# Value weight loaded in three tiles, and normalised rows turned ahead of the key tiles

### What does this kernel compute?

```python
hidden = jnp.concatenate([context, latents], axis=1)   # latents = layernorm(x)
q = (latents @ Wq.T).reshape(b, q_len, H, HD)           # 8 batches, 128 + 128 rows of 512
k = (hidden @ Wk.T).reshape(b, s_len, KV, HD)           # H, KV, HD = 16, 4, 96
v = (hidden @ Wv.T).reshape(b, s_len, KV, HD)
attn = softmax((q @ k) * scale)
x = x + tanh(g_xattn) * ((attn @ v) @ Wo.T)
x = x + tanh(g_ffn) * ffn(layernorm(x))
```

### What does the change do?

The value weight is loaded by three transfers, one for each tile, each with a semaphore of its own. Two identity turns stand in front of `v0` instead of eight, and the two behind `v2` are left out. `H0` goes ahead of `k0`, `H1` ahead of `k1`, and `k2` goes behind `V0`.

```diff
-    H2 i8 v0 v1 v2 i2 H3 l V2 a V3 k0 k1 H0 H1 k2 V0 q0 q1 z K0 q2 y q3 Z K1 ...
+    H2 i2 v0 v1 v2 H3 l V2 a V3 H0 k0 H1 k1 V0 k2 q0 q1 z K0 q2 y q3 Z K1 ...
...
-        wv_in, wo_in = sem("wv_in"), sem("wo_in")
+        wv_in, wo_in = [sem(f"wv_in{j}") for j in range(QT)], sem("wo_in")
...
-            sp.dma_start(wv_raw[:], Wv.rearrange("(p t) d -> p t d", t=QT)).then_inc(wv_in, 16)
+            for j in range(QT):
+                sp.dma_start(wv_raw[:, j], Wv.rearrange("(p t) d -> p t d", t=QT)[:, j]).then_inc(wv_in[j], 16)
...
-                        raw, arrived, count = {..., "v": (wv_raw, wv_in, 16), ...}[job[0]]
+                        raw, arrived, count = {..., "v": (wv_raw, wv_in[t % QT], 16), ...}[job[0]]
```

More of the change, by code:

```diff
@@ L70 @@
 PRO_STEPS = """
-    H2 i8 v0 v1 v2 i2 H3 l V2 a V3 k0 k1 H0 H1 k2 V0 q0 q1 z K0 q2 y q3 Z K1 q4 q5 K2 q6 q7 Q0.0 q8 o6 Q0.1 q9 o7 Q0.2 o8 q10
+    H2 i2 v0 v1 v2 H3 l V2 a V3 H0 k0 H1 k1 V0 k2 q0 q1 z K0 q2 y q3 Z K1 q4 q5 K2 q6 q7 Q0.0 q8 o6 Q0.1 q9 o7 Q0.2 o8 q10
     Q1.0 S8 q11 o9 E8 Q1.1 o10 o11 V1 R8 n o0 o1 b Q1.2 o2 o3 S9 o4 o5 t E9""".split()
@@ L1197, in project @@
                         t = int(job[1:])
-                        raw, arrived, count = {"k": (wk_raw, wk_in, 16), "v": (wv_raw, wv_in, 16), "q": (wq_raw, wq_in[t // QT % KV], 16)}[job[0]]
+                        raw, arrived, count = {"k": (wk_raw, wk_in, 16), "v": (wv_raw, wv_in[t % QT], 16), "q": (wq_raw, wq_in[t // QT % KV], 16)}[job[0]]
                         pe.wait_ge(arrived, count)
```

### What did one profiled run look like?

One profiled execution on the slowest core, in us unless ns is written; L12 is line 12 of the kernel. 1 busy time (PEld: TensorE's weight loads), 2 busy tenths in 40 slices (PEclk: granted clock), 3 DMA queues, 4 the chain that ended last, 5 costly groups with the idle time before them and its releaser, 6 DMA issues.

```text
span 547.9 us, 8405 instructions
## 1 busy us (share of the span) xinstructions
PE 534.7 (98%) x3059; PEld 462.9 (84%) x3059; DVE 359.0 (66%) x710; ACT 270.9 (49%) x727; POOL 154.2 (28%) x217
## 2 busy tenths in 40 slices
PE   8999999999999999999999998999999999999997
PEld 8788898879988989988889886888888878888885
DVE  4698799887799977699876898578443422121123
ACT  3576777645677655677654476556332321111110
POOL 1013645633545623535512558110000000000000
PEclk9999999999999999999999999999999999999999
DMA  8925948877957875748736935322643103100001
GB/s 335 354 100 218 335 161 284 275 261 214 316 187 268 273 234 194 247 141 248 236 133 202 343 114 168 115 77 101 190 117 103 35 0 114 41 1 0 1 0 77
DMA packets 41925, 93.28 MB, mean 170 GB/s; under 512 B 4824, under 2 KB 15082, under 8 KB 41886
## 3 DMA queue, kind: packets, MB, share of 16 engines
q1 hardware_dynamic: 31982, 53.83, 29.0%
q10 hardware_dynamic: 6048, 22.02, 12.6%
q0 software_dynamic: 3856, 16.91, 9.2%
HBM read 73.75 MB, written 19.07 MB: 169 GB/s over the span
## 4 chain that ended last, share of the span: by engine, by line
PE 84%; DVE 9%; ACT 3%; POOL 2%; issue 1%; DVEq 0%; ACTq 0%; POOLq 0%
PE ps_ring L1162 19%; PE ps_ring L1133 12%; PE ps_ring L1273 11%; PE ps_scores L1133 10%; PE ps_ring L1260 7%; PE ps_scores L1240 7%; PE ps_pt L1313 5%; PE ps_ring L1313 5%; PE ps_pt L1248 4%; ACT probs L737 1%; PE ps_ring L1219 1%; PE ps_ring L1201 1%; DVE negmax L993 1%; POOL x1n L563 1%; DVE v_sb L846 1%
## 5 line engine op out<-in xcount | busy, mean ns | idle before, releaser
L574 POOL TENSOR_SCALAR probs<-probs,rsums 128x256 f32<-128x256 f32 x128 | 61.8, 496 | 60.0 <-DVE rsums L998 60.0
L1162 PE MATMUL ps_ring<-hT,wqT 128*128 128x256 f32 x576 | 76.3, 286 | 0.0
L1162 PEld LDWEIGHTS ps_ring<-hT,wqT 128*128 128x128 f32 x576 | 71.7, 191 | 1.5 <-DVE wqT L986 0.5
L1273 PE MATMUL ps_ring<-woT,oT 128*128 128x512 f32 x288 | 72.5, 396 | 0.2 <-DVE oT L1008 0.2
L737 ACT ACTIVATE probs<-ps_scores,negmax 128x256 f32<-128x256 f32 x128 | 58.6, 470 | 27.3 <-DVE negmax L993 27.2
L1133 PE MATMUL ps_ring<-x2T,wgu 128*128 128x512 f32 (+1 forms) x288 | 67.9, 390 | 0.0
L1273 PEld LDWEIGHTS ps_ring<-woT,oT 128*128 128x128 f32 x288 | 53.6, 188 | 13.3 <-DVE oT L1008 0.6
L611 POOL TENSOR_TENSOR dq_q<-dq_q,dq_t 128x688 f32<-128x688 f32 (+2 forms) x27 | 41.2, 1524 | 82.8 <-DVE dq_q L908 82.7
L1133 PEld LDWEIGHTS ps_ring<-x2T,wgu 128*128 128x128 f32 (+1 forms) x288 | 53.2, 186 | 11.7
L1133 PE MATMUL ps_scores<-x2T,wgu 128*128 128x512 f32 (+1 forms) x240 | 56.4, 390 | 0.0
L1133 PEld LDWEIGHTS ps_scores<-x2T,wgu 128*128 128x128 f32 (+1 forms) x240 | 44.3, 185 | 10.0
(11 more groups left out here) (126 smaller groups left out, 933.7 us busy)
## 6 DMA issues: line engine op xcount, KB each, us to landing
woT<-wo_scratch ACTq DMA_DIRECT2D x42, 512.0 KB, 5.1
wo_scratch<-woT SPq DMA_DIRECT2D x12, 512.0 KB, 3.6
wgu_scratch<-dq_q SPq DMA_DIRECT2D x16, 344.0 KB, 3.9
st_gu<-wgu_scratch SPq DMA_DIRECT2D x20, 256.0 KB, 5.0
wq_raw<-in_L_xattn_Wq_dram SPq DMA_DIRECT2D x4, 768.0 KB, 8.2
wo_raw<-in_L_xattn_Wo_dram SPq DMA_DIRECT2D x1, 3072.0 KB, 18.1
dq_q<-_L_ffn_gate_qweight_dram SPq DMA_DIRECT2D x8, 344.0 KB, 5.7
dq_q<-in_L_ffn_up_qweight_dram SPq DMA_DIRECT2D x8, 344.0 KB, 4.5
```

The costliest lines, as they stand in the source:

```text
L574: op = nc.gpsimd.tensor_scalar(probs[:, u % 2, h], probs[:, u % 2, h], rsums[:, u % 2, h:h + 1], 1.0, ALU.mult, ALU.mult)
L1162: op = nc.tensor.matmul(dst, stationary(a, c), moving(b, c), start=(c == 0 and n == 0), stop=(c == DC - 1 and n == len(PASSES) - 1))
L1273: op = nc.tensor.matmul(bank, oT[:, u % 2, pa, j], woT[u // 2 % 2][:, j, pb], start=(j == 0 and n == 0), stop=(j == QT - 1 and n == len(PA ...
```

### How fast was the old version?

| | before |
|---|---|
| time, median of three (us) | 548.9 |
| the profiled execution: its time / its span (us) | 549.68 / 547.9 |
| TensorE matmul busy | 534.7 us, 98% |
| VectorE / ScalarE / GpSimd busy | 66% / 49% / 28% |
| idle of TensorE in the first 24 us, by what ended it | 1.5 us constants, 0.7 us hT, 0.2 us v_sb, 0.2 us wvT |
| value weight's load issued (768 KB, one transfer) | 1.18 us, for 0.42 us |
| layer norm's last step on VectorE, rows of both batches | 13.03 to 14.03 us |

### What was predicted before the run?

TensorE, busy 98% of the span, was taken to bound the first 24 us by its order and the evacuations behind it. V0 2.3 us earlier, K0 1.5 us further behind: net 0.8 us earlier, 548.1 us, range 547.0 to 549.2.

### Did it help?

New time over old: 1.0013, so close to no change.

The changed kernel takes 549.65 us in the median (548.58 to 551.18), the kernel before, timed beside it, 549.09 us (548.22 to 549.71): ratio 1.0013, 95% interval 1.0007 to 1.0018. It is slower by about 0.6 us.

What follows compares the result with a forecast made beforehand.

Steps and rivals of the forecast that it cites:

- third step: From V0 to K0: with k2 behind V0, its evacuation queues behind V0's, so K0 falls 1.5 us further behind V0.
- first step: Head: weight in thirds, first tile landing at about 4.4 us, two identity turns; V2 starts near 8.2 us instead of 9.06.
- second step: H0 ahead of k0 and k1: H0's turn to V0 2.1 us instead of 2.85, V0 near 14.7 us, 2.3 us earlier.
- nothing later would absorb the difference: After K0: the net 0.8 us gain stays to the end, since TensorE hardly idles.
- The way named for a loss: Before V0: the rows' norm holds H0, V0 gains nothing, K0's 1.5 us stay lost: 550.4 us; chance of slower 0.11.

### Why was the prediction wrong?

The main cause of the 0.6 us: the turn (transpose) of the last key tile (k2) was put behind a value product (V0), and the first key product (K0) cannot start before that tile is split into its high and low part. ScalarE and VectorE empty the PSUM banks in the order of the list, so k2's copies queue behind V0's and are done 2.1 us after V0 ends; TensorE then stands idle for 0.95 us in front of K0, where it did not wait for the split key weight (wkT) at all before. With k2 put ahead of V0 again, and nothing else altered, that wait is gone and the kernel takes 548.00 us instead of 549.65 (ratio to before 0.9980 instead of 1.0013). With the load and identity turns of before, the same move takes 549.63 us to 548.80 (1.0007 to 0.9994).

The forecast was 548.1 us (547.0 to 549.2), 0.8 us faster; measured were 549.65, 0.6 us slower. It was a sum of three steps along TensorE: up to the first value product (V2) 0.8 us won, from V2 to V0 1.5 us won, from V0 to K0 1.5 us lost. What the runs put in their place is about nothing, 1.0 us won and 1.6 us lost, which adds up to the 0.6 us. Point by point:

- The third step held: that K0 falls further behind V0 was said, and its size was nearly right, 1.5 us forecast and 1.60 measured (2.98 us from V0 to K0 before, 4.58 after). In the three other traces with that order V0 to K0 was 4.57 to 4.62 us. The Trainium skill, "TensorE: Matmul & The Clock Gate", section "Architectural detail: the array is 16× 32×32, not 1× 128×128", calls ScalarE and VectorE strict first-in-first-out; the trace agrees, with V0's copy on ScalarE at 18.81 us and k2's behind it from 19.35 us.
- The first step failed: three transfers and eight identity turns fewer were to bring V2 from 9.06 to 8.2 us. It priced the landing of the first tile alone, near 4.4 us, and took the other two to be there when their turns came. The first tile landed at 4.0 us, but the second only 5.1 us after its issue, at 6.7 us, and the third at 7.4 us, where the whole weight in one transfer had landed at 5.9 us. TensorE waited 0.94 us for the second, and V2 started at 9.51 us. In a second trace of the same kernel it was 0.29 us and 8.74 us. The step also took the end of the slow turns, 7.4 us, for fixed; in that first trace all turns of the value weight were slow. Over all traces V2 started no earlier with three transfers and two identity turns, at 7.85, 8.74, 8.87 and 9.51 us, than with one transfer and ten, at 7.93, 8.24 and 9.06 us. With the three transfers and fewer turns alone, in the old order, the median was 549.02 us against 549.14 (ratio 1.0001): no gain to be seen. With the new order but k2 ahead of V0 it was 548.00 us with three transfers and two turns, and 548.80 with one and ten. So what the step is worth stays open between a small loss and the 0.8 us that was forecast; why the thirds land late, and what ends the slow turns, stays open too. The sum of the step was 0.2 us off besides: before, V2 started 0.83 us behind the end of the last weight turn (8.23 to 9.06 us), so an end at 7.6 us gives 8.4 us and not 8.2.
- The second step was mis-sized: the turn of the first normalised rows (H0) ahead of the key tiles was to shorten V2 to V0 by 1.5 us (2.3 us earlier at V0, of which 0.8 from the first step). It shortened it by 1.02 us in the change and by 1.06 us with the new order alone (7.97 us before, 6.95 and 6.91). H0's turn to V0 was forecast as 2.1 us and is 2.14. The rest is lost ahead of H0, which now stands where the layer norm is not yet done: TensorE waited there for the normalised rows 0.34 us with the new order alone and 0.26 us with three transfers and all identity turns. In the first trace of the change most of it lies elsewhere: V2 itself took 2.61 us instead of 2.32, and H0 began 0.11 us after the product in front of it ended.
- So the order by itself is a loss of 1.60 - 1.02 = 0.58 us, where the sum had it as zero: the 1.5 us won up to V0 and the 1.5 us lost to K0 cancelled on paper. In the three other traces of that order the loss from V2 to K0 is 0.47 to 0.56 us. With the order alone the kernel took 549.63 us against 549.14, though the interval of that ratio, 0.9998 to 1.0015, does not exclude zero. With k2 ahead of V0, V2 to K0 takes 10.41 and 10.49 us against 10.95 before: the rows ahead of the key tiles win 0.5 us by themselves.
- That nothing later would absorb the difference held for the two traces compared: from K0 to the end of the span it is 527.89 us before and 527.96 after. That they agree so closely is in part chance, since the other six traces range from 527.45 to 527.96 us; one wait of TensorE in it, for a copy of VectorE near 30 us, was 0.65 us in these two traces and 0.21 to 0.63 us in the others.
- The way named for a loss was that the norm holds H0, V0 gains nothing and the 1.5 us to K0 stay, 550.4 us. A part of it happened: waiting for the norm took up to 0.35 us, not all of the gain, and 1.02 us were too little to cover the 1.60 us lost from V0 to K0.

### What carries over to other kernels?

When engines copy out results in list order, a small job moved behind a large one is delayed twice: its own turn, and the large one's copies in front of its own. Ask for each moved job who needs its copy first, and count from the end of the large job to the end of both copies (here 2.1 us) against the work that stands in between (here three turns, 1.5 us).

A load cut into thirds lets its first part be used sooner, but the last part can land later than the whole did (here at 6.4 to 7.4 us against 5.5 to 5.9); where the consumer needs all parts before the next product, forecast the last one's landing, not the first's.

A gain of 0.1 to 0.2% must be weighed against what the start of the kernel varies by from one execution to the next. One trace on either side put 0.45 us on the load and its turns that a second trace of the same kernel took back.

### What did the runs show of the hardware?

The slow pace of the first turns ended at very different times in executions whose TensorE instructions up to the second value product were the same. With the single transfer and all identity turns, the twelve turns of the value weight took 2.14 us in the trace before, 1.47 us with the new order of the later turns and 1.53 us with that order but the last key tile ahead of V0; the first value product (V2) started at 9.06, 8.24 and 7.93 us. With three transfers and two identity turns, the weight loads of these turns took 231 ns in the median in the trace of the change and 142 ns in that of the change with the last key tile ahead of V0, although TensorE had paused longer there, 1.28 us against 0.94. The granted clock does not tell a slow stretch: it reads 1.00, the level of 2.4 GHz, throughout the slow stretch of the changed kernel. Its rows by stretch show it: length, TensorE's weight loads busy (and their count), granted clock, DMA share, GB/s.

```profile
4.00:6.00 2.00, 1.42 (x7) 1.00 0.93 279
6.00:8.00 2.00, 1.24 (x7) 1.00 1.01 338
8.00:10.00 2.00, 1.70 (x9) 1.00 1.07 410
```

The Trainium skill, "TensorE: Matmul & The Clock Gate", section "What's actually happening", says that the clock starts throttled, and that the same kernel shows different counts of slow matmuls from run to run. The turns' times here vary in that way; that it was the clock, no row shows.

Three transfers of 256 KB on one queue did not land like a third of one of 768 KB each. The single transfer, issued at 1.18 us, had landed 4.3 to 4.7 us later in three traces, at 5.5 to 5.9 us; the third of the three, issued at about 2.1 us, took 4.3 to 5.3 us in five traces and landed at 6.4 to 7.4 us. Over 4 to 6 us the DMA engines moved 367 to 396 GB/s in the three traces with one transfer (385 before) and 234 to 286 GB/s in the five with three (279 in the changed kernel). Why is not shown: in the kernel a third also reads 2 KB for each partition where the whole reads 6 KB, and no run alters that alone.
